# GRU stage of a graph-network kernel: last step's messages gathered into DRAM ahead, fewer node tiles interleaved, another order on VectorE

## The edit

The slot tiles of step 2 are now gathered one per time from the end of step 1 on, into three of the six message buffers, stored from there to DRAM in one transfer each, and loaded back by one plain transfer each into the other three. Only 60 node tiles of step 2 are spread over step 1, so 38 remain behind it. VectorE's loop has another order: `gated` of a tile comes first, then `diff`, `pre`, `mix`, `add`, and `sum_msgs` of the next tile near the end; `skip`, `moments` and `averages` act on a tile one time older. The line of semaphores `out_there` is split in two.

```diff
@@ -2248,7 +2248,7 @@
     order = []
     node = {s: [Item("node", s, t) for t in range(TILES)] for s in range(3)}
     slot = {s: [Item("slot", s, t) for t in range(SLOT_TILES)] for s in range(3)}
-    early = 80
+    early = 60
     for s, ahead in ((0, 4), (1, 8)):
         order += node[s][0:ahead]
         for t in range(SLOT_TILES):
...
@@ -2281,6 +2281,8 @@
     h = [g.x3, g.dram("h1", [N + EP, D]), g.dram("h2", [N + EP, D])]
     h_turned_d = [None, g.dram("h1_turned", [TILES, P, NB]), g.dram("h2_turned", [TILES, P, NB])]
     slot_x = g.dram("slot_x", [EP, D])
+    ahead = g.dram("msgs_ahead", [EP, D])
+    HALF = MSGS // 2
     IN, SLOT_IN, H_IN, Z, GATES, NEW, OUT, NORMED, SUMS, MASKS = 4, 3, 4, 3, 3, 3, 3, 7, 2, 3
 
     ctx, sb, ps = scope(g)
...
@@ -2306,7 +2308,11 @@
         gate_ps = ps("gate_ps", [P, 4, 512])
         back_ps = ps("back_ps", [P, 2, 512])
 
-        msgs_there = Line(g, "msgs_there", cells, MSGS, 16 * NJ, "pool_dma")
+        last_cells = [i for i in cells if i.final]
+        msgs_there = Line(g, "msgs_there", [i for i in cells if not i.final], MSGS, 16 * NJ, "pool_dma")
+        ahead_there = Line(g, "msgs_ahead", last_cells, HALF, 16 * NJ, "pool_dma")
+        ahead_stored = Line(g, "msgs_parked", last_cells, HALF, 16, "dma")
+        ahead_back = Line(g, "msgs_back", last_cells, HALF, 16, "dma")
         slot_x_there = Line(g, "slot_x_there", [i for i in cells if i.step == 0], SLOT_IN, 16 * NJ, "pool_dma")
         slot_x_stored = Line(g, "slot_x_stored", [i for i in cells if i.step == 0], SLOT_IN, 16, "dma")
         slot_x_back = Line(g, "slot_x_back", [i for i in cells if i.final], SLOT_IN, 16, "dma")
...
@@ -2343,6 +2349,10 @@
             elif not item.slot:
                 out_stored.back(eng, item, NORMED)
 
+        def out_there(item):
+
+            return skipped if item.final else copied_out
+
         def state(item):
             return slot_h[:, item.t, :] if item.slot else node_h[:, nodes.index(item) % H_IN, :]
 
...
@@ -2353,6 +2363,18 @@
             if item.slot:
                 return slot_rows[:, slot_rows_items.index(item) % SLOT_IN]
             return rows_in[:, rows_in_items.index(item) % IN]
+
+        def msgs_of(item):
+
+            if item.final:
+                return msgs[:, HALF + item.t % HALF]
+            return msgs[:, msgs_there.at(item) % MSGS]
+
+        def half_free(eng, half, k):
+
+            if k < HALF:
+                place = max(p for p in range(len(msgs_there.items)) if p % MSGS == half * HALF + k)
+                a_turned.this(eng, msgs_there.items[place])
 
         def rows_of(table, item):
             return table[item.first_row:item.first_row + NB, :].rearrange("(p j) w -> p (j w)", j=NJ)
...
@@ -2369,6 +2391,16 @@
             for n, item in enumerate(m):
                 scale_time.setdefault(m[-1].n + 5 + n, []).append(item)
         tail = LN_GROUP + 9
+        last_kept = [max(k for k, i in enumerate(kept) if i.step == s) for s in range(2)]
+        fetch_time, time = {}, -4
+        for p, item in enumerate(cells):
+            if item.final:
+                time += 1
+            elif p >= MSGS:
+                time = max(time, cells[p - MSGS].n + 1)
+            if item.step and item.t == 0:
+                time = max(time, kept[last_kept[item.step - 1]].n + 5)
+            fetch_time.setdefault(time, []).append(item)
 
         with g.block() as block:
             @block.vector
...
@@ -2402,17 +2434,32 @@
                         p = rows_there.at(item)
                         if p >= IN:
                             before = rows_in_items[p - IN]
-                            (out_there if before.final else h_turned).this(sp, before)
+                            (skipped if before.final else h_turned).this(sp, before)
                         rows_there.inc(sp.dma_start(flat(residual(item)), rows_of(g.x3, item)), item)
                     elif item.slot and item.final:
                         before = slot_rows_items[slot_rows_items.index(item) - SLOT_IN]
                         if before.final:
-                            out_there.this(sp, before)
+                            skipped.this(sp, before)
                         else:
                             h_turned.this(sp, before)
                             slot_x_stored.this(sp, before)
                         slot_x_back.inc(sp.dma_start(flat(residual(item)), rows_of_slot(slot_x, item)), item)
 
+                def park(time):
+                    for item in fetch_time.get(time, []):
+                        if item.final:
+                            ahead_there.this(sp, item)
+                            ahead_stored.inc(sp.dma_start(rows_of_slot(ahead, item), flat(msgs[:, item.t % HALF])), item)
+
+                def load_msgs(item):
+                    if item is None or not (item.slot and item.final):
+                        return
+                    half_free(sp, 1, item.t)
+                    if item.t >= HALF:
+                        a_turned.back(sp, item, HALF)
+                    ahead_stored.this(sp, item)
+                    ahead_back.inc(sp.dma_start(flat(msgs_of(item)), rows_of_slot(ahead, item)), item)
+
                 def rows_of_slot(table, item):
                     return table[item.t * NB:(item.t + 1) * NB, :].rearrange("(p j) w -> p (j w)", j=NJ)
 
...
@@ -2449,6 +2496,8 @@
                     load_rows(at(time + 4), 0)
                     load_state(at(time + 4))
                     load_rows(at(time), 2)
+                    park(time - 1)
+                    load_msgs(at(time + 4))
                 for line in (rows_stored, out_stored, node_h_stored, slot_x_stored):
                     line.upto(sp, line.items[-1])
 
...
@@ -2464,7 +2513,7 @@
                     if item.slot:
                         scaled.this(pe, item)
                         summed.back(pe, item, 1)
-                        a_turned.inc(turn(g, turn_ps[:, 1], msgs[:, msgs_there.at(item) % MSGS]), item)
+                        a_turned.inc(turn(g, turn_ps[:, 1], msgs_of(item)), item)
 
                 def products(item):
                     if item is None:
...
@@ -2498,7 +2547,8 @@
                     if item is None:
                         return
                     h_there.this(pe, item)
-                    out_there.back(pe, item, 2)
+                    if item.n >= 2:
+                        out_there(order[item.n - 2]).this(pe, order[item.n - 2])
                     of = new_state(item)
                     for j in range(NJ):
                         last = nc.tensor.transpose(back_ps[:, item.n % 2, j * D:(j + 1) * D], of[:, j * P:(j + 1) * P],
...
@@ -2682,31 +2732,36 @@
                                   item)
 
                 for time in times(-3, 5):
+                    gated(at(time))
                     diff(at(time - 1))
+                    pre(at(time))
+                    mix(at(time - 1))
+                    skip(at(time - 4))
+                    add(at(time - 1))
+                    moments(at(time - 4))
+                    scale_msgs(at(time + 2))
+                    averages(at(time - 4))
                     sum_msgs(at(time + 1))
-                    mix(at(time - 1))
-                    skip(at(time - 3))
                     spreads(at(time - 4))
-                    add(at(time - 1))
-                    moments(at(time - 3))
-                    scale_msgs(at(time + 2))
-                    averages(at(time - 3))
-                    gated(at(time))
-                    pre(at(time))
 
             @block.gpsimd
             def _(pool):
                 bound = pool.to_reg(N - 1)
 
                 def fetch(item):
-                    p = msgs_there.at(item)
                     if item.t == 0 and item.step:
                         rows_stored.upto(pool, kept[last_kept[item.step - 1]])
-                    a_turned.back(pool, item, MSGS)
+                    if item.final:
+                        half_free(pool, 0, item.t)
+                        ahead_stored.back(pool, item, HALF)
+                        there, to = ahead_there, msgs[:, item.t % HALF]
+                    else:
+                        a_turned.back(pool, item, MSGS)
+                        there, to = msgs_there, msgs_of(item)
                     for j in range(NJ):
                         idx = (dst.other_i if item.step == 0 else slots.ref)[:, slots.column(item.t * NJ + j)]
-                        msgs_there.inc(pool.indirect_dma_start(
-                            out=msgs[:, p % MSGS, j, :], out_offset=None, in_=h[item.step],
+                        there.inc(pool.indirect_dma_start(
+                            out=to[:, j, :], out_offset=None, in_=h[item.step],
                             in_offset=bass.IndirectOffsetOnAxis(ap=idx, axis=0)), item, 16)
                     if item.step == 0:
                         slot_rows_free(item)
...
```

(22 more changed lines are left out.)

## What the kernel has to compute

```python
for i in range(NUM_STEPS):                       # 3
    m = h @ W[i]
    msg = edge_weight[:, None] * m[src]
    agg = jax.ops.segment_sum(msg, dst, num_segments=n_nodes)
    h = _gru_cell(agg, h, w_ih, w_hh, b_ih, b_hh)
# _gru_cell: r = sigmoid(gi_r + gh_r); z = sigmoid(gi_z + gh_z); n = tanh(gi_n + r * gh_n)
#            return (1 - z) * n + z * h
...
x = _layernorm(x + L3(x))
```

## Baseline

| what | value |
|---|---|
| time, median of 3 runs | 9023.05 us (9011.87 to 9029.77) |
| profiled execution | 9015.5 us, span 9013.8 us |
| busy over the whole span | PE 4996.8, DVE 4954.5, ACT 2964.6, POOL 5082.6 us |
| POOL layer-norm power L2730, x74 in all | mean 1915 ns |
| step 0 of the GRU | about 6490 to 7200 us (last gather of x issued at 7204.4) |
| step 1 and 80 node tiles of step 2 | about 7200 to 8335 us (first gather of h at 7259.7) |
| 18 node tiles of step 2 | about 8335 to 8447 us |
| 49 slot tiles of step 2 | about 8447 to 9014 us |

### One profiled run, no edit

One profiled execution on the slowest core, in us unless ns is written; L12 is line 12 of the kernel. 1 busy time (PEld: TensorE's weight loads), 2 busy tenths in 40 slices (PEclk: granted clock), 3 DMA queues, 4 the chain that ended last, 5 costly groups with the idle time before them and its releaser, 6 DMA issues. The chain is left out here.

```text
span 9013.8 us, 103898 instructions
## 1 busy us (share of the span) xinstructions
PE 4996.8 (55%) x19115; PEld 3416.6 (38%) x19115; DVE 4954.5 (55%) x18195; ACT 2964.6 (33%) x6054; POOL 5082.6 (56%) x5084
## 2 busy tenths in 40 slices
PE   6545551009666444444433843830089988888664
PEld 5444440006566333333433532520045544433332
DVE  3756661004577221224557337359967777878755
ACT  3022220001355101113420100148856655555422
POOL 0035554767677776776776556555566632221577
PEclk9977775555677555555555555555599999999887
DMA  7133342222588111117741231235556654454322
GB/s 212 37 120 116 116 116 89 53 54 78 135 202 197 29 22 20 22 27 194 164 112 43 70 105 44 69 122 191 187 180 204 201 172 159 158 158 140 116 74 63
DMA packets 773325, 1030.43 MB, mean 114 GB/s; under 512 B 214814, under 2 KB 417523, under 8 KB 772294
## 3 DMA queue, kind: packets, MB, share of 16 engines
q1 hardware_dynamic: 549558, 766.04, 26.9%
q0 software_dynamic: 138560, 158.70, 9.8%
q10 hardware_dynamic: 84944, 103.00, 3.6%
HBM read 567.39 MB, written 472.53 MB: 115 GB/s over the span
## 5 line engine op out<-in xcount | busy, mean ns | idle before, releaser
L1012 PE MATMUL pass_sum_ps<-pass_sums,pass_carry 1*128 1x129 f32 (+2 forms) x1960 | 739.8, 479 | 47.7 <-ACT pass_sums L1028 47.7
L999 PE MATMUL pass_sum_ps<-pass_scaled,pass_same 128*128 128x136 f32 (+1 forms) x784 | 278.4, 474 | 870.9 <-DVE pass_carry L983 697.8
L1028 ACT COPY pass_sums<-pass_sum_ps 128x129 f32<-128x129 f32 (+2 forms) x980 | 241.4, 246 | 1561.6 <-PE pass_sum_ps L1012 1535.7
L999 PE MATMUL pass_sum_ps<-pass_rowbuf,pass_same 128*128 128x129 f32 (+1 forms) x1176 | 420.2, 475 | 430.0 <-DMA pass_rowbuf<-hid_a,pass_stage_gather 286.4
L2487 PE MATMUL pass_gate_ps<-pass_node_h,w_hid 128*128 128x512 f32 x1176 | 613.6, 648 | 42.2 <-ACT pass_new L2520 42.2
L481 PE MATMUL pass_look_ps<-pass_hist_sb,pass_oh_t 98*125 98x256 f32 x1600 | 444.9, 427 | 342.3 <-DVE pass_junk_lo L525 341.9
L1298 ACT ACTIVATE pass_x_sb<-pass_y,pass_ln_shift,pass_ln_rstd 128x128 f32<-128x128 f32 x1176 | 482.5, 480 | 443.6 <-POOL pass_ln_shift L1290 437.7
L2708 POOL DMA_INDIRECT pass_msgs<-h,slot_ref x392 | 406.6, 1037 | 321.7 <-PE pass_turn_ps L1245 165.1
L1012 PEld LDWEIGHTS pass_sum_ps<-pass_sums,pass_carry 1*128 1x128 f32 x1960 | 487.6, 308 | 242.5 <-issue 118.8
L579 POOL DMA_INDIRECT rec_dst<-pass_rec_stage,pass_place x200 | 238.6, 1193 | 588.0 <-issue 316.0
L934 POOL DMA_INDIRECT agg_dst<-pass_sums,pass_stage_scatter x392 | 409.7, 1045 | 267.7 <-issue 138.3
(11 more groups left out here) (285 smaller groups left out, 15305.2 us busy)
## 6 DMA issues: line engine op xcount, KB each, us to landing
h<-pass_rows_out SPq DMA_DIRECT2D x294, 256.0 KB
pass_agg<-agg_dst SPq DMA_DIRECT2D x196, 272.0 KB
pass_xin<-in_x_dram SPq DMA_DIRECT2D x196, 256.0 KB
x<-pass_x_sb ACTq DMA_DIRECT2D x196, 256.0 KB
pass_xin<-x SPq DMA_DIRECT2D x196, 256.0 KB
pass_rows_in<-x SPq DMA_DIRECT2D x196, 256.0 KB
h_turned<-pass_node_new SPq DMA_DIRECT2D x196, 256.0 KB
pass_node_h<-h_turned SPq DMA_DIRECT2D x196, 256.0 KB
```

The costliest lines, as they stand in the source:

```text
L999: nc.tensor.matmul(sum_ps[:, u, 0:wide], same[:, half, u, :], scaled[:, half, u, 0:wide], start=True, stop=False)
L1012: ins = nc.tensor.matmul(sum_ps[:, u, 0:wide], carry[0:1, half, u, :], prev, start=False, stop=True)
L1028: ins = nc.scalar.copy(sums[:, half, u, 0:wide], sum_ps[:, u, 0:wide])
```

## Expected

Bounds: PE in step 0, the coupled PE and DVE loop in step 1, POOL in the last slot stage. Terms +130 + 40 - 89 + 143 + 17 = +241 us gave 9265 us, range 9090 to 9390.

## Measured

The kernel now needs 12.4% more time.

The changed kernel takes 10143.61 us (median of 4 runs, 10133.85 to 10149.11) against 9019.77 us of the kernel before (4 runs): ratio 1.1244, 95% interval 1.1225 to 1.1264. That is 1124 us more, where 241 were forecast, and far outside the range. The way was right, the size was not.

A forecast was written before the change was run, and what follows sets the result against it.

The forecast's parts named there:

- Slower, because the sum of the next tile's messages stands just before that tile's gate: VectorE's new order: DVE idles 4.45 us per slot tile for PE's r, z and n; slower overall, chance 0.83.
- Step 0, +130 us: Step 0, PE-bound: the new DVE order adds about 2.7 us for each of 49 slot tiles, +130 us.
- Step 1, +40 us and -89 for the tiles taken out: Step 1: 17.6 us of DVE work plus 4.45 is the 21.9 already taken, +40 with friction; 20 tiles removed return 89.
- Last slot tiles, 11.2 us each, hardly under POOL's 11.6: Last slot stage: DVE's 6.9 us per slot tile plus 4.45 gives 11.2, against POOL's 11.6 us per tile.
- +17: Last slot stage's term in the sum, +17 us; the prediction's text gives 549 us with 35 of drain, against 567.
- Late node tiles at POOL's pace, +143 us: Node tiles after step 1: 34 of 38 run at POOL's 6.5 us, about 255 us where 18 took 112, +143.
- Parking costs what it gives: Parking moves last-stage gathers into the node tiles before; POOL's work stays the same, 5.4 us per gathered tile.
- the prediction's way to the other side: Scan no obstacle, tanh wait gone, POOL without gap from step 1's end: tail about 110 us shorter, 8915 us; faster 0.13.
- The wait for tanh ahead of diff goes: VectorE's loop: its wait for tanh before diff disappears, part of the way to the other side; no separate size given.

## Review

### Why the prediction was right in its way and far off in size

The main cause of the 1124 us is the new order of VectorE's loop, which puts VectorE and TensorE in series. In that loop `gated`, called the gate here, comes first: it waits for TensorE's products of a tile, and what stands behind it in the loop (the scaling and the sum of messages, and the residual add of a final tile, one of step 2) is needed by TensorE for what it does next. Put on the kernel before alone, without the parking and with 80 early tiles, the order made it 1142 us slower (10162.6 against 9020.6 us); the changed kernel with VectorE's old order took 8910.0 us, 1.2% less than the kernel before. The forecast had one of the three handoffs, and no slower clock behind it.

**Slower, because the sum of the next tile's messages stands just before that tile's gate: right.** The forecast had this as its reason. TensorE can't begin a slot tile's products before the sum, and VectorE stands at the gate until they are done. With the sum alone moved ahead of the gate the changed kernel took 9566.0 us, 578 less than its 10143.6.

**Step 0, +130 us: the term was mis-sized, +414 was measured.** The forecast counted 2.7 us per slot tile for one handoff, the sum. There were two. The scaling of the messages also stood behind the gate now, and TensorE's turn (transposition) of them comes ahead of the next tile's products, so TensorE waited 48.5/18 = 2.7 us for that too (between 6700 and 7100 us), beside 60.3/18 = 3.35 us for the sum. The forecast overlooked it because in the kernel before the scaling stood ahead of the gate: in step 0 of that kernel the turn follows the scaling within 0.1 us (7013.19 to 7013.25 us) and TensorE waits 0.4 us in all between 6700 and 7100 us. The third part is the clock: the granted share fell from 1.00 to 0.88, and four products after a wait took 3.31 us instead of 1.88. A group of two node tiles and a slot tile took 22.3 us on average, where it took 13.65: 6.0 us of waits and 2.6 us of slow products, times 49, make 421, about the 414 measured. With sum and scaling both ahead of the gate, step 0 took 678 us, less than the 694 of the kernel before.

**Step 1, +40 us and -89 for the tiles taken out: the step failed, +406 was measured.** The forecast argued that VectorE's 17.6 us of work per slot tile with its neighbours, plus 4.45 us for the products of the slot tile, is what they took anyway. That leaves out that TensorE waits as well, on other tiles: between 8200 and 8900 us it stood 86.6 us for the sum, 72.2 us for the scaling and 81.7 us for the residual add of a final tile. The last was not in the forecast at all: the add now acts one time later and behind the gate, and TensorE needs its PSUM buffer for the turn back that follows at once. Moved ahead of the gate once the other two were, it gave 290 us over all final tiles, in step 1 and behind it (9116.2 to 8825.9 us). The -89 for the 20 tiles taken out was near: with the old order step 1 took 971.7 us, 110 less than before.

**Last slot tiles, 11.2 us each, hardly under POOL's 11.6: mis-sized, 13.64 us were measured.** The chain was rightly seen as VectorE's work and then the products (the forecast's own 6.9 and 4.45 make 11.35, not 11.2); two parts were missing. The turn of the next messages goes into a PSUM buffer that the scan has just read, so its 0.9 us stand in the chain. And the products took 6.0 us instead of 4.45, since at a mean granted clock of 0.75 the first two pairs after the wait took 1.91 and 1.72 us instead of 1.02. From the first scan of this stage to the end the changed kernel took 719.7 us against 570.8, +149 where the forecast had +17. The chain passed POOL's 11.6 us, so freeing POOL of gathers brought next to nothing: with the new order the whole kernel took 10143.6 us with parking and 10162.6 (one run) without.

**Late node tiles at POOL's pace, +143 us: +142 was measured, in part by luck.** From the first gather of step 2 to the first scan of a last slot tile the kernel before took 101.3 us with 18 node tiles, the changed kernel 243.2 with 38. The pace was right: with sum, scaling and residual add ahead of the gate, 28 tiles' gathers and 14 layer norm powers took 180 us of this stretch, 6.4 us per tile (6.5 forecast). But 34 tiles of 6.5 us are 221 of the forecast's 255; the other 34 us it gave to four tiles. With the old order the stretch took 215.6 us, only 114 more than before. In the changed kernel TensorE's wait for the residual add, which the forecast didn't have, was there too (112.3 us in 39 waits from 9174 to 9500 us).

**Parking costs what it gives: wrong, and 11.2 us per last slot tile against POOL's 11.6 hid it.** With the old order a tile took mostly 7.68 us, and the 49 scans, first to last, 378.8 us instead of 501.3: 123 less, which the forecast had given away to the order. (In the kernel before, the first dozen scans are 7.7 us apart; then 7.7 and 15.5 alternate, 11.6 on average.) With 110 less in step 1, 114 more for the late node tiles, and some smaller differences at the start and the end, parking and the moved tiles alone gained 108 us (9017.7 to 8910.0 us, ratio 0.9877, interval 0.9861 to 0.9894). That the prediction's way to the other side had 110 is luck: it had VectorE's wait for tanh gone, and in this kernel that wait is there (69.3 us in 400 of step 0, 69.4 in the kernel before).

**The wait for tanh ahead of diff goes: true.** In the same 400 us the changed kernel shows none of it. With sum, scaling and residual add ahead of the gate, and the difference behind it, the kernel took 8825.9 us, 84 less than with the old order. How much of the 84 is this wait is not shown, for the two loops differ in other places too. The idea in the change was sound; what went with it behind the gate was not.

The handoffs don't add up one by one. The residual add alone moved ahead of the gate gave 92 us, moved last 290: in the last slot tiles two waits of 2.47 and 2.80 us became one of 4.99, because TensorE then arrived early at the next thing it lacked, and a tile still took 13.67 us. In step 1 its wait for the add fell from 81.7 to 15.9 us in 700, and the one for the scaling rose from 72.2 to 104.3.

### What to carry to other kernels

When an in-order engine gets a new order, list everything that its partner needs from it before the instruction at which it will now wait: each such thing that stands behind the wait puts the two engines in series, and both fall idle at once. Here three inputs of TensorE stood behind a gate that waits for TensorE; the same loop with those three ahead of the gate was 2.1% faster than the kernel before instead of 12.4% slower. The sign is seen in the profile after: all engines' busy shares fall together (in step 0 from 199 to 145, 156 to 94, 130 to 79 and 125 to 70 of 200 us) and no engine is the bottleneck.

The Trainium skill, Perfetto Trace Analysis, section Engine Utilization, says that in a well-optimized kernel at least one engine should approach full utilization. The traces agree: in step 0 TensorE was busy 199.1 of 200 us before, 145.5 after, and 200.0 again once sum and scaling stood ahead of the gate.

### What the runs showed of the hardware that was not expected

TensorE's clock falls with short waits in a loop, again in each pass of it. One last slot tile of the changed kernel, in windows of 1 us (us, PE, PEld, DVE, ACT, POOL, PEclk, DMA share, GB/s):

```profile
9659.00:9660.00 1.00, 0.00 (x0) 0.00 (x0) 1.00 (x2) 0.66 (x1) 0.00 (x0) 1.00 0.00 0
...
9662.00:9663.00 1.00, 0.00 (x0) 0.00 (x0) 1.00 (x6) 0.00 (x0) 0.00 (x0) 0.50 0.80 305
...
9665.00:9666.00 1.00, 1.00 (x2) 0.34 (x1) 0.00 (x0) 0.00 (x0) 0.74 (x3) 0.50 0.29 83
...
9668.00:9669.00 1.00, 1.00 (x3) 0.40 (x3) 0.00 (x0) 0.69 (x1) 0.69 (x2) 1.00 0.14 52
```

TensorE had waited 2.47 us and done one turn of 0.63 when the granted clock fell; then it waited 2.80 us more. From 9661 to 9667 us the clock was 0.50 (the level of 1.2 GHz), and behind it 1.00 (2.4 GHz) again. So a mean of 0.75 is time at two levels. The products pay for it right after the waits: 1.91 and 1.72 us for the first two pairs, 1.02 for the later ones.

What this costs is read from TensorE's own work for a last slot tile, its period less its waits: 13.64 - 5.27 = 8.37 us in the changed kernel; 10.24 - 2.47 = 7.77 with the sum and the scaling ahead of the gate, where after the one wait the clock is 0.50 from 8743 to 8746 us; 7.08 - 0.86 = 6.22 with all three ahead, and 7.68 - 1.44 = 6.24 with the old order, where the clock stays at 1.00 (8600 to 8614 and 8640 to 8656 us). The same operations thus cost 2.1 us more per tile behind waits of 2.47 and 2.80 us, and nothing more behind waits of 0.86 or 1.44. Over longer windows: where TensorE was busy 199.1 of 200 us the granted clock was 1.00; with waits of 2.7 and 3.3 us in a period of 22.3 it was 0.88, with waits of 2.47 and 2.80 us in a period of 13.64 it was 0.75. The Trainium skill, Trainium Architecture — The Big Picture, section What this means for kernel authors, says that the engine runs at 1.2 or 2.4 GHz depending on recent activity; these rows agree.
